# High parts first in split-precision products, and copies in two halves: a two-layer transformer on TensorE

## The diff under test

- `product` takes a list of outputs and of terms. Each step now runs the terms with the high part of the operand made on the chip first, for all its outputs, and the term with its low part last.
- ScalarE copies the high part of the turned tokens, the context and the turned sums (`normal_t`, `context`, `o_t`) in two halves, each with a signal of its own. Products of the first half start on the first signal, those of the second on the second, and the low term waits for VectorE. VectorE waits for both halves, and then subtracts in one piece as before.
- `down` starts on a new signal `h_ready`, given when ScalarE has written the high part of the hidden values, ahead of the copy that the low part needs.
- `v` waits for nothing new; its order of terms changes.
- `RUNS` has new run lengths for both layers.

```diff
@@ -75,9 +75,9 @@
 
 
 RUNS = [
-    [0, 3, 4, 1, 1, 3, 3, 1, 1, 1, 1, 1, 2, 1, 2, 2, 3, 1, 8, 1, 2, 1, 1, 1, 1, 1, 3, 1, 2, 1, 1, 3, 2, 1, 2,
-     1, 2, 1, 1, 1, 5, 1, 2, 1, 7, 2, 5],
-    [1, 3, 1, 1, 1, 2, 2, 1, 1, 1, 1, 1, 1, 1, 2, 2, 2, 1, 2, 1, 1, 3, 2, 1, 1, 3, 3, 1, 6, 2, 2, 5],
+    [2, 3, 3, 3, 1, 1, 2, 1, 1, 1, 1, 1, 3, 1, 1, 1, 1, 1, 2, 1, 7, 1, 1, 2, 1, 1, 1, 1, 7, 1, 1, 1, 1, 1, 3,
+     2, 3, 1, 1, 1, 1, 1, 5, 1, 1, 2, 2, 1, 9],
+    [0, 1, 1, 2, 1, 3, 4, 1, 1, 2, 1, 1, 1, 1, 1, 2, 4, 1, 2, 2, 1, 1, 1, 4, 3, 1, 5, 1, 1, 1, 2, 5],
 ]
 
 
@@ -225,6 +225,10 @@
     def parts(job):
 
         return KT if job[0] in "qk" and f"{job[1]}_{job[0]}" in folded else 1
+
+    def copies(job):
+
+        return KT if job[0] in ("context", "normal_t", "o_t") else parts(job)
 
     groups = [step[1:] for step in steps if step[0] == "scores"]
     sums = [("heads", a, b) for a in attentions for b in range(2)] + [("down", 3)]
@@ -329,7 +333,8 @@
             v.down_ready = signal("down_ready", "pe", [(("down", 3), "ffn")])
             v.exp_done = signal("exp_done", "act",
                                 [(job[:3], job[1:]) for job in ring_jobs if job[0] == "scores"])
-            v.f_ready = signal("f_ready", "act", split_events(split_jobs))
+            v.f_ready = signal("f_ready", "act", split_events(split_jobs, copies))
+            v.h_ready = signal("h_ready", "act", [(("split", *job), job) for job in up_jobs])
             v.v_ready = signal("v_ready", "act", events("v"))
             v.c_ready = signal("c_ready", "act", events("c"))
             v.heads_ready = signal("heads_ready", "act", events("heads"))
@@ -600,8 +605,9 @@
                     act.wait_ge(v.ring_ready.sem, v.ring_ready.value(seq, what[1:]))
                     for m in range(2):
                         at, column = slice(m * half, (m + 1) * half), 2 * what[2] + m
-                        act.activation(hi[:, at], bank[:, at], ACT.Relu if first else ACT.Gelu,
-                                       bias=b1[:, column:column + 1])
+                        last = act.activation(hi[:, at], bank[:, at], ACT.Relu if first else ACT.Gelu,
+                                              bias=b1[:, column:column + 1])
+                    last.then_inc(v.h_ready.sem, 1)
 
                     before, back = ring_before(up_jobs.index(what[1:]), len(up_jobs), FRING)
                     if seq.begun(back):
@@ -615,9 +621,13 @@
                     job, (hi, _, width) = what[1:], split_to(v, what[1:])
                     bank, n = bank_of(v, job), width // parts(job)
                     act.wait_ge(v.ring_ready.sem, v.ring_ready.value(seq, job))
-                    if parts(job) == 1:
+                    for t in range(KT if job[0] not in "qk" else 0):
+                        act.activation(hi[:, t * width // KT:(t + 1) * width // KT],
+                                       bank[:, t * width // KT:(t + 1) * width // KT], ACT.Copy)\
+                            .then_inc(v.f_ready.sem, 1)
+                    if job[0] in "qk" and parts(job) == 1:
                         act.activation(hi, bank[:, 0:width], ACT.Copy).then_inc(v.f_ready.sem, 1)
-                    for t in range(KT if parts(job) > 1 else 0):
+                    for t in range(KT if job[0] in "qk" and parts(job) > 1 else 0):
                         column = columns_of[f"{job[1]}_{job[0]}"] + t
                         act.activation(hi[:, t * n:(t + 1) * n], bank[:, t * n:(t + 1) * n], ACT.Identity,
                                        bias=qk_b[:, column:column + 1]).then_inc(v.f_ready.sem, 1)
@@ -783,7 +793,7 @@
                 elif what[0] == "split":
                     job, (hi, lo, width) = what[1:], split_to(v, what[1:])
                     n = width // parts(job)
-                    dve.wait_ge(v.f_ready.sem, v.f_ready.value(seq, (*job, parts(job) - 1)))
+                    dve.wait_ge(v.f_ready.sem, v.f_ready.value(seq, (*job, copies(job) - 1)))
                     for t in range(parts(job)):
                         at = slice(t * n, (t + 1) * n)
                         if job[0] == "up":
@@ -888,13 +898,12 @@
                 done, event = reading_done(v, sums[before])
                 pe.wait_ge(done.sem, done.value(seq, event, back))
 
-            def product(out, stationary, moving, start=True, stop=True):
-
-                tiles = len(stationary[0])
-                for k in range(tiles):
-                    for i, (x, y) in enumerate(((0, 0), (1, 0), (0, 1))):
-                        last = pe.matmul(out, stationary[x][k], moving[y][k], start=start and k == 0 and i == 0,
-                                         stop=stop and k == tiles - 1 and i == 2)
+            def product(outs, terms, ks=range(KT), start=False, stop=False):
+
+                sums = [(out, stationary[x][k], moving[y][k]) for k in ks for out, stationary, moving in outs
+                        for x, y in terms]
+                for n, (out, stationary, moving) in enumerate(sums):
+                    last = pe.matmul(out, stationary, moving, start=start and n == 0, stop=stop and n == len(sums) - 1)
                 return last
 
             def columns(pair, at, n, tiles=KT):
@@ -903,11 +912,6 @@
 
             def repeated(tile, times, n=P):
                 return tile.rearrange("p (a q) -> p a q", a=1).to_broadcast([P, times, n])
-
-            def split_ready(v, seq, step, *job):
-
-                back = turns_ago(("split", *job), step)
-                pe.wait_ge(v.lo_ready.sem, v.lo_ready.value(seq, (*job, parts(job) - 1), back))
 
             def step(s, seq, what, ending=False):
                 v = slots[s]
@@ -937,28 +941,30 @@
                                                 v.z[:, u, k * P:(k + 1) * P], ident[:, :])
                     last.then_inc(v.ring_ready.sem, 1)
                 elif what[0] in ("q", "k"):
-                    if what[0] == "q" or a == "sa":
-                        split_ready(v, seq, what, "normal_t", ln_of[a])
-                    else:
-                        split_ready(v, seq, what, *(("context",) if first else ("normal_t", "cn")))
+                    job = ("normal_t", ln_of[a]) if what[0] == "q" or a == "sa" else \
+                        ("context",) if first else ("normal_t", "cn")
+                    back = turns_ago(("split", *job), what)
+                    pe.wait_ge(v.f_ready.sem, v.f_ready.value(seq, (*job, 0), back))
                     n, tokens = (SEQ, nt) if what[0] == "q" or a == "sa" else (CTX, ct)
                     w = f"{a}_{what[0]}"
                     bank = take_bank(v, seq, what)
-                    for t in range(KT):
-                        last = product(bank[:, t * n:(t + 1) * n], columns((w_hi[w], w_lo[w]), t * P, P),
-                                       columns(tokens, 0, n))
-                    last.then_inc(v.ring_ready.sem, 1)
+                    outs = [(bank[:, t * n:(t + 1) * n], columns((w_hi[w], w_lo[w]), t * P, P), columns(tokens, 0, n))
+                            for t in range(KT)]
+                    product(outs, ((0, 0), (1, 0)), range(1), start=True)
+                    pe.wait_ge(v.f_ready.sem, v.f_ready.value(seq, (*job, 1), back))
+                    product(outs, ((0, 0), (1, 0)), range(1, KT))
+                    pe.wait_ge(v.lo_ready.sem, v.lo_ready.value(seq, (*job, 0), back))
+                    product(outs, ((0, 1),), stop=True).then_inc(v.ring_ready.sem, 1)
                 elif what[0] == "v":
                     tokens, tiles, rows = (ht, 2, P) if a == "sa" else (ct, 1, CTX)
                     w = f"{a}_v"
                     bank = take_bank(v, seq, what)
-                    for u in range(tiles):
-                        out = bank[0:rows, u * D:(u + 1) * D]
-                        last = product(out, columns(tokens, u * P, rows), columns((w_hi[w], w_lo[w]), 0, D),
-                                       stop=w not in folded)
-                        if w in folded:
-                            last = pe.matmul(out, v_rows[:, 0:rows], v_b[:, :], start=False, stop=True)
-                    last.then_inc(v.ring_ready.sem, 1)
+                    outs = [(bank[0:rows, u * D:(u + 1) * D], columns(tokens, u * P, rows),
+                             columns((w_hi[w], w_lo[w]), 0, D)) for u in range(tiles)]
+                    product(outs, ((0, 0), (0, 1)), start=True)
+                    for out, _, _ in outs if w in folded else ():
+                        pe.matmul(out, v_rows[:, 0:rows], v_b[:, :], start=False, stop=False)
+                    product(outs, ((1, 0),), stop=True).then_inc(v.ring_ready.sem, 1)
                 elif what[0] == "max":
 
                     t, n = what[2:]
@@ -1063,32 +1069,45 @@
                     last.then_inc(v.ring_ready.sem, 1)
                 elif what[0] == "o_proj":
                     w = f"{a}_o"
-                    split_ready(v, seq, what, "o_t", a)
+                    job = ("o_t", a)
```

(41 more changed lines are left out.)

## The program it belongs to

```python
# layer 0
h = layer_norm(x, ln1_g, ln1_b)
x = x + mha(h, h, h, sa_wq, sa_wk, sa_wv, sa_wo, causal=True)
h = layer_norm(x, ln2_g, ln2_b)
x = x + mha(h, ctx, ctx, ca_wq, ca_wk, ca_wv, ca_wo, causal=False)
h = layer_norm(x, ln3_g, ln3_b)
x = x + (relu(h @ ffn_w1 + ffn_b1) @ ffn_w2 + ffn_b2)
# layer 1
xq, c = layer_norm(x, qn_w, qn_b), layer_norm(ctx, cn_w, cn_b)
q, k, v = xq @ q_w, c @ kv_w[:, :C], c @ kv_w[:, C:]
x = x + softmax(where(mask, neg, q k^T * scale)) v @ proj_w + proj_b
h = layer_norm(x, n2_w, n2_b)
x = x + gelu(h @ fc1_w + fc1_b) @ fc2_w + fc2_b
```

## Where the time went without the edit

| | |
|---|---|
| time, median of 3 runs | 5678.94 us (5677.91 to 5679.73) |
| time of the profiled execution | 5677.11 us |
| its span | 5675.3 us, 111880 instructions, granted clock 0.97 |
| TensorE matmuls (PE) | 5204.2 us busy, 92%, x44572 |
| TensorE weight loads (PEld) | 4649.5 us, 82%, x44572 |
| VectorE (DVE) | 3377.1 us, 60%, x7521 |
| ScalarE (ACT) | 3221.9 us, 57%, x6336 |
| GpSimd (POOL) | 528.3 us, 9%, x588 |

### Profiler output for the unedited kernel

The page is one execution under the profiler, slowest core; times in us unless marked ns, Lnnn a source line. Parts: engine busy times, 40 slices in busy tenths (PEclk is TensorE's granted clock), DMA queues, the critical chain, the costliest instruction groups (busy, mean ns, idle before and its releaser), DMA issues. The chain is left out here.

```text
span 5675.3 us, 111880 instructions
## 1 busy us (share of the span) xinstructions
PE 5204.2 (92%) x44572; PEld 4649.5 (82%) x44572; DVE 3377.1 (60%) x7521; ACT 3221.9 (57%) x6336; POOL 528.3 (9%) x588
## 2 busy tenths in 40 slices
PE   4999999999999999999999995999999999999998
PEld 4888888888888888888888874888888888888887
DVE  5666666666666666666666654555555555555554
ACT  1555555555555555555555552666566566666565
POOL 0000000000000000000000000111111111111111
PEclk7999999999999999999999996999999999999999
DMA  3444444454444445444444432222222222222221
GB/s 70 63 63 69 69 67 62 69 68 67 62 70 67 68 61 71 66 68 61 72 65 68 61 56 52 53 55 59 53 58 53 58 56 58 53 54 60 53 58 41
DMA packets 449103, 348.45 MB, mean 61 GB/s; under 512 B 164528, under 2 KB 447568, under 8 KB 448592
## 3 DMA queue, kind: packets, MB, share of 16 engines
q1 hardware_dynamic: 448592, 341.30, 36.9%
HBM read 59.00 MB, written 33.55 MB: 16 GB/s over the span
## 5 line engine op out<-in xcount | busy, mean ns | idle before, releaser
L813 DVE TENSOR_REDUCE L_neg<-L_ring 128x4 f32<-128x480 f32 (+2 forms) x1792 | 1124.6, 667 | 141.0 <-PE L_ring L978 98.5
L651 ACT ACTIVATE L_probs<-L_ring 120x512 f32<-120x512 f32 (+1 forms) x1792 | 960.2, 604 | 257.4 <-PE L_ring L1019 126.3
L603 ACT ACTIVATE L_big_hi<-L_ring,L_b 128x256 fp32r<-128x256 f32 x1024 | 432.0, 477 | 682.8 <-PE L_ring L896 666.3
L1016 PE MATMUL L_ring<-L_qs,L_ks 104*120 104x256 f32 (+1 forms) x3072 | 624.7, 303 | 118.8 <-DVE L_neg L813 111.0
L790 DVE TENSOR_TENSOR L_big_lo<-L_split,L_big_hi 128x512 fp32r<-128x512 f32 x512 | 354.0, 691 | 552.6 <-ACT L_split L611 551.7
L896 PE MATMUL L_ring<-L_ht_hi,L_w_hi 128*128 128x256 f32 x2048 | 594.9, 290 | 91.8 <-DVE L_ht_lo L792 91.8
L1016 PEld LDWEIGHTS L_ring<-L_qs,L_ks 104*120 104x120 f32 (+1 forms) x3072 | 465.3, 192 | 207.6 <-DVE L_neg L813 124.3
L628 ACT ACTIVATE L_qs<-L_ring 8x1024 fp32r<-8x1024 f32 x384 | 390.4, 1017 | 389.2 <-PE L_ring L1001 382.5
L896 PE MATMUL L_acc<-L_w_hi,L_big_hi 128*128 128x256 f32 x2048 | 587.3, 287 | 20.9 <-DVE L_big_lo L790 18.2
L896 PE MATMUL L_acc<-L_w_lo,L_big_hi 128*128 128x256 f32 x2048 | 576.6, 282 | 0.0
L896 PE MATMUL L_acc<-L_w_hi,L_big_lo 128*128 128x256 f32 x2048 | 575.2, 281 | 0.0
(11 more groups left out here) (197 smaller groups left out, 12537.6 us busy)
## 6 DMA issues: line engine op xcount, KB each, us to landing
L_qs<-L_probs SPq DMA_DIRECT2D x1152, 128.0 KB, 4.2
L_ks<-L_probs SPq DMA_DIRECT2D x384, 128.0 KB, 4.5
L_ks<-L_probs SPq DMA_DIRECT2D x768, 60.0 KB, 3.5
L_xin<-in_x SPq DMA_DIRECT2D x64, 256.0 KB, 4.2
middle<-L_x SPq DMA_DIRECT2D x64, 256.0 KB, 4.0
L_xin<-middle SPq DMA_DIRECT2D x64, 256.0 KB, 3.1
out<-L_x SPq DMA_DIRECT2D x64, 256.0 KB, 2.2
L_cin<-in_ctx SPq DMA_DIRECT2D x128, 120.0 KB, 4.0
```

Source lines behind the costliest of these rows:

```text
L603: act.activation(hi[:, at], bank[:, at], ACT.Relu if first else ACT.Gelu, bias=b1[:, column:column + 1])
L651: act.activation(probs_of(v, (a, g))[0:rows, 512 * n:512 * n + 512], bank_of(v, (*what, n))[0:rows, :], ACT.Exp, scale=DK ** -0.5).then_in ...
L813: dve.tensor_reduce(out, scores, AX.X, ALU.max, negate=True).then_inc(v.maxed.sem, 1)
L1016: last = pe.matmul(two[:, i, :], ks[:, pair, e, 0:keys], qs[:, pair, :], start=i == 0, stop=first and a == "ca" and i == 1)
```

## Expected

The prediction took TensorE to bound the kernel, with gains only from removing its waits. From 5679 us it took 45 (turned tokens), 15 (feed-forward sum) and 14 (new orders), giving 5605 us, range 5530 to 5680 us.

## Measured

Change in run time: -2.3%.

The changed kernel takes 5546.69 us (median of 4 runs, 5546.20 to 5549.72) against 5678.42 us of the kernel before in the same runs: a ratio of 0.9767, interval 0.9756 to 0.9779, 132 us less. The forecast was 5605 us in a range of 5530 to 5680 us: the side and the range were right, and the gain was 1.8 times the 74 us forecast.

The account below looks back on a forecast made before the run.

Parts of the forecast that it names:

- TensorE sets the time: Whole kernel: TensorE is busy 2850.74 of 3000 us in layer 0 and 2114.06 of 2350 us in layer 1.
- VectorE and ScalarE have room: Both layers: these engines are not the limit, so only what keeps TensorE waiting counts.
- The ln3 wait of 1.42 us shrinks by 0.7 us, 45 us in all: Products of turned tokens, nearly all layer 0: half-copy start and eight high-part matmuls save 0.7 us x 64 = 45 us.
- 15 us for the feed-forward sum: Feed-forward sum's waits for its low part: about 15 of 18.2 us saved.
- Some 140 us more of ScalarE: ScalarE: some 640 more instructions of perhaps 0.22 us, 140 us on an engine 57% busy, little reaching TensorE.
- 14 us for new orders, by the waits for maxima and by the clock: Layer 1: new orders can move the scores' 111.0 us of waits for maxima and so the 0.94 clock; 14 us saved.
- The way to the other side: Layer 0: waits for maxima, delayed exponentials and heads, lower clock, giving 5740 us; chance of over 0.2% slower 0.12.

## Review

### Why the prediction was right in its range, and short in its size

**The main cause.** The gain has two parts, and both were measured. (1) Products that start on the high part: with the change's code (high parts first, half copies, the early start of `down`) and the old orders the kernel took 5612.05 us, 68 us less than before. (2) The new orders on top of that, another 65 us, to 5546.69 us. Most of (2) can be had without touching TensorE's order: moving only GpSimd's addition of the feed-forward bias ahead of the other slot's ln2 statistics, with the old orders otherwise, took the kernel from 5612.05 to 5567.01 us, 45 us. In the old orders that 1.3 us addition ran beside VectorE's normalisation of the ln2 rows, one instruction of which then took about 1.36 us in place of 0.41, once per element, on the chain that TensorE's next transposes wait for. The new orders have no such collision. They also trade waits: the first feed-forward product's 0.47 us is filled, and the ln3 transposes wait 0.70 us instead, so that the transposes of layer 0 wait as long as with the old orders (50.1 and 44.6 us in 2500 us). How much of the 65 us would be lost if the collision came back within the new orders was not tried. The remaining 20 us are other moves; in layer 1, where the new order puts the value product between a head sum and its transposes, 0.15 us per element (33.45 to 33.30).

**The two parts are not independent.** The new orders on the old code made it *slower*, 5755.46 us against 5680.35. They leave low parts less time; in layer 1 the output projection stood 1.41 us idle right behind its transposes, and with the code of the change it waits 0.47 us for half a copy. The changed kernel with all its products held until their low part is there took 5761.11 us. So with the new orders the place of the waits is worth 214 us. The code as a whole is worth 209 us with the new orders (5755.46 to 5546.69) and 68 with the old ones; the place of the waits was not tried alone with the old ones.

**Point by point:**

- *TensorE sets the time.* Right. Every run's time follows its waits. But the reading that VectorE and ScalarE have room, and so count only as far as they hold TensorE, hid that VectorE is on TensorE's chain at the norms, between an output product and the transposes of the next norm; 60% busy over the span says nothing of that stretch.
- *The ln3 wait of 1.42 us shrinks by 0.7 us, 45 us in all.* The mechanism was right and the size somewhat low: the gap went from 1.41 to 0.47 us, 0.94 us per element or 60 us. What was missed is that part of it came back behind it: the transposes' waits for normalised rows rose from 16.0 us in 59 waits to 52.9 us in 107, the new ones ahead of those of the ln2 rows. With GpSimd's step moved they were gone again. This is with the old orders; in the changed kernel the first feed-forward product waits for nothing, and the ln3 transposes wait instead.
- *15 us for the feed-forward sum.* Right in kind: its 14.4 us of waits in layer 0 are gone with the old orders too. Predicted for the code in all: 60 us; measured: 68. That these came so near is partly luck, as a saving that was put too low and returned waits that were not foreseen worked against each other.
- *Some 140 us more of ScalarE.* Too high and harmless: two half copies of 0.38 us overlap and take 0.66 us together where a whole one took 0.60, and ScalarE's busy time rose by 25 us. Whole copies made the changed kernel 19 us slower (5565.23 us).
- *14 us for new orders, by the waits for maxima and by the clock.* This is the step that failed, in size and in cause. The new orders gave 65 us, and the collision of GpSimd's addition with VectorE's normalisation, for which the sum had no term, accounts for 45 us when it is removed alone. The waits for maxima stayed, as the rows of the same stretch of layer 1 (3800 to 5400 us) show, before and after, and so did the granted clock, 0.96 in that stretch and 1.00 in the middle of layer 0.

```profile
PE L_ring L1016 <- DVE L_neg L813: 84.6, 48, 1.8
```

```profile
PE L_ring L1022 <- DVE L_neg L823: 84.7, 48, 1.8
```

- *The way to the other side:* new orders that bring waits for maxima into layer 0, 5740 us. None came. The real danger was another: these orders need the early start, and without it the kernel is at 5755 us.

**What a reader could have seen before.** VectorE's normalisation of ln2 and ln3 rows (`L_z<-L_x`) had a mean of 648 ns and the same instruction on ln1's rows 410, at equal shape. Two means for one shape is the sign of something that hits some of them, and a list of the groups with one line for each form shows it.

One more trap: TensorE's busy time fell from 5204.2 to 5152.1 us with 44572 matmuls in both. A matmul's record is 0.28 us long and the next one starts 0.12 us after it, so the end of the last one before a wait counts as busy, and the idle rows price a wait some 0.16 us too low. In the middle of layer 0 matmuls were busy 2375.72 of 2500 us before and 2414.15 after, 1.6% more, and weight loads 2091.18 and 2153.21, 3.0% more, while the time per element fell by 3.0%. The Trainium skill, Perfetto Trace Analysis, section Identifying the Most-Contended Engine, says that matmul busy time is not a good measure of how close a kernel is to its limit, because matmuls are pipelined, and names the weight loads' busy share as one of two better ones. Here the traces agree: the weight loads' rise of 3.0% is the one that matches the time.

### What to carry to other kernels

Start a split product on the part that is ready first and put the wait for the late part ahead of its own term; then search the order again, because an order that suits early starts can be worse than the old one without them (5755 us against 5680). Before a reordering of TensorE's work, look at where the small engines' steps fall: when one form of a VectorE instruction has two durations, find what runs beside the slow one, and try to move that single step (45 us here). A filler moved into one gap often only moves the wait (5669 us after such a move, against 5612), so follow the chain of every engine that walks the list.

### What the runs showed of the hardware

- A GpSimd addition of 128x512 float32 in SBUF (1.3 us) held up both kinds of VectorE instruction on SBUF alone that met it. The normalisation of 256 columns took about 1.36 us in place of 0.41 and the subtraction of two SBUF operands of 512 columns 1.72 in place of 0.69, while instructions that read one operand from PSUM kept their 0.69 us beside the same addition. The addition itself took 1.27 to 1.31 us in the mean with and without such a neighbour, and in every collision it had begun first. The Trainium skill, SBUF — State Buffer, section SBUF: two separate sides, gives a reason: the two engines share a pair of ports under an exclusive lock, which VectorE wants in a two-port mode or, against a GpSimd instruction that reads SBUF, for two SBUF inputs, and whoever comes second is blocked for the whole instruction of the first. The trace agrees in that the stretched normalisations, which began 0.07 us after the addition, all ended 0.15 us after its end. The subtraction has two SBUF inputs; in which of the two cases the normalisation is, no run here shows.
- Half a copy of PSUM by ScalarE (128x256) took 0.38 us and a whole one (128x512) 0.60. Two halves in a row overlap and took 0.66 us, so the split costs 0.06 us a copy, not 2 x 0.38 - 0.60 = 0.16.
- The granted clock of layer 1 did not follow TensorE's idle time: it was 0.96 in its middle before and after, so mostly at the upper of its two levels, 2.4 GHz, and for the rest at 1.2 GHz, and 0.99 in the kernel held for low parts, which has more waits and is slower. Why, was not tried.
